# Attention over 16 batches on one core: where in a slot the next batch's normalised rows are transposed

**Profiler page.** The page is one execution under the profiler, slowest core; times in us unless marked ns, Lnnn a source line. Parts: engine busy times, 40 slices in busy tenths (PEclk is TensorE's granted clock), DMA queues, the critical chain, the costliest instruction groups (busy, mean ns, idle before and its releaser), DMA issues.

```text
span 4237.8 us, 87338 instructions
## 1 busy us (share of the span) xinstructions
PE 4097.2 (97%) x30720; PEld 2501.5 (59%) x30720; DVE 3063.8 (72%) x5662; ACT 2655.3 (63%) x4874; POOL 896.8 (21%) x1285
## 2 busy tenths in 40 slices
PE   5999999999999999999999999999999999999998
PEld 3665656556565565655656566565665656556664
DVE  6777767677676777767677676776767767677777
ACT  4766656566565665656656566565665656666664
POOL 3004022030221302213031130311203112031221
PEclk9999999999999999999999999999999999999999
DMA  3001010010100101001010000100001000010100
GB/s 137 1 1 61 1 42 21 5 58 1 44 19 10 53 1 44 19 29 34 1 47 16 31 31 1 49 14 34 29 1 49 14 34 29 2 48 14 38 14 21
DMA packets 56856, 116.39 MB, mean 27 GB/s; under 512 B 4768, under 2 KB 4768, under 8 KB 56352
## 3 DMA queue, kind: packets, MB, share of 16 engines
q1 hardware_dynamic: 56352, 109.86, 7.5%
HBM read 76.28 MB, written 33.55 MB: 26 GB/s over the span
## 4 chain that ended last, share of the span: by engine, by line
PE 94%; issue 3%; DVE 2%; ACT 1%; DMA 0%; POOL 0%; SPq 0%; ACTq 0%; DVEq 0%; POOLq 0%
PE ps_f L398 30%; PE ps_t L368 23%; PE ps_o L381 22%; PE ps_s L354 17%; PE ps_t L438 1%; ACT probs L733 1%; DVE probs L501 0%; ACT pt L721 0%; PE ps_s L398 0%; DVE ht_lo L521 0%; DVE ps_s L509 0%; DMA w_stage<-in_L_gnn_w_qkv 0%; DVE w_stage L687 0%; DVE o_t L532 0%; DVE w_part L652 0%
## 5 line engine op out<-in xcount | busy, mean ns | idle before, releaser
L721 ACT ACTIVATE pt<-ps_t 128x512 f32<-128x512 f32 x2048 | 1107.9, 594 | 1088.6 <-PE ps_t L368 1088.6
L509 DVE CUSTOM_DVE_ANT_0 ps_s<-ps_s,mask,score_scale 128x1024 f32<-128x1024 f32 x1024 | 1278.2, 1290 | 429.0 <-PE ps_s L354 423.2
L733 ACT ACTIVATE probs<-ps_s,neg_max 128x1024 f32<-128x1024 f32 x1024 | 1142.4, 1116 | 294.7 <-PE ps_t L368 276.8
L368 PE MATMUL ps_t<-ident,probs 128*128 128x128 f32 x8192 | 1110.5, 278 | 16.5 <-DVE ht_lo L521 5.9
L368 PEld LDWEIGHTS ps_t<-ident,probs 128*128 128x128 f32 x8192 | 913.8, 141 | 342.2 <-issue 277.2
L381 PE MATMUL ps_o<-pt,v 128*64 128x256 f32 x8192 | 996.8, 385 | 1.0 <-DVE ot_lo L516 1.0
L501 DVE TENSOR_SCALAR probs<-probs,inv_sum 128x1024 f32<-128x1024 f32 x1024 | 792.6, 774 | 35.8
L381 PEld LDWEIGHTS ps_o<-pt,v 128*64 128x64 f32 x8192 | 543.1, 136 | 393.8 <-issue 172.2
L499 DVE RECIPROCAL inv_sum<-row_sum 128x1 f32<-128x1 f32 x1024 | 167.9, 164 | 480.1 <-ACT probs L733 474.3
L354 PE MATMUL ps_s<-k_hi,q_lo 64*128 64x512 f16 x2048 | 400.0, 387 | 68.8 <-issue 66.4
L819 POOL TENSOR_TENSOR o_aff<-o_mv,eps 128x1 f32<-128x1 f32 x128 | 27.9, 218 | 1884.7 <-DVE o_mv L553 1884.7
(11 more groups left out here) (106 smaller groups left out, 3888.2 us busy)
## 6 DMA issues: line engine op xcount, KB each, us to landing
xt<-in_x SPq DMA_DIRECT2D x128, 256.0 KB, 2.8
w_stage<-in_x SPq DMA_DIRECT2D x32, 1024.0 KB, 6.5
out<-xt SPq DMA_DIRECT2D x120, 256.0 KB, 2.0
pt<-in_adj SPq DMA_DIRECT2D x2, 2048.0 KB, 10.1
w_stage<-in_L_gnn_w_qkv SPq DMA_DIRECT2D x4, 768.0 KB, 8.2
out<-w_stage SPq DMA_DIRECT2D x8, 256.0 KB, 2.0
v<-in_L_gnn_w_proj SPq DMA_DIRECT2D x1, 1024.0 KB, 14.6
bias_b<-in_L_gnn_b_proj SPq DMA_DIRECT2D x1, 256.0 KB, 14.7
```

The lines of the kernel that those rows point to most:

```text
L368: last = nc.tensor.transpose(ps_t[:, half, i, :], probs[:, h, t * P:(t + 1) * P], ident[:])
L509: nc.vector.tensor_tensor_reduce(ps_s[:, h, :], ps_s[:, h, :], mask[:, j, :], score_scale[:], HUGE, ALU.add, ALU.min, neg_max[:, h:h + 1]) ...
L721: nc.scalar.activation(pt[:, c, h, half * 4:half * 4 + 4, col:col + P], ps_t[:, half, :, :], ACT.Copy).then_inc(pt_ready, 1)
L733: nc.scalar.activation(probs[:, h, :], ps_s[:, h, :], ACT.Exp, bias=neg_max[:, h:h + 1], scale=-1.0, accum_out=row_sum[:, h:h + 1]).then_i ...
```

**Old kernel.**

- time, median of 3 runs: 4238.72 us (4236.01 to 4240.23)
- profiled execution: 4239.63 us, span 4237.8 us
- PE busy: 4097.2 us (97%)
- DVE busy: 3063.8 us (72%)
- ACT busy: 2655.3 us (63%)
- POOL busy: 896.8 us (21%)
- chain that ended last: PE 94%, issue 3%, DVE 2%, ACT 1%

**Reference program.**

```python
h = jnp.maximum(_layernorm(x), 0.0)
qkv = (h @ w_qkv).reshape(b, n, 3, H, hd).transpose(2, 0, 3, 1, 4)
q, k, v = (qkv[0], qkv[1], qkv[2])
attn = jnp.einsum('bhnd,bhmd->bhnm', q, k) * scale
attn = jnp.where(attn_mask[None, None] == 0, -jnp.inf, attn)
attn = jax.nn.softmax(attn, axis=-1)
o = jnp.einsum('bhnm,bhmd->bhnd', attn, v).transpose(0, 2, 1, 3).reshape(b, n, d)
o = o @ w_proj + b_proj
ln = (o - mu) * jax.lax.rsqrt(var + LN_EPS) * ln_gamma + ln_beta
out = x + o + ln
```

**Patch.** On TensorE the next batch's rows are transposed after both heads' transposes and both parts of the projection unit, ahead of the values. They now wait for the copies of head 1 instead of head 0. The wait for `ht` to be read moves from head 1's transposes in the same slot to head 0's in the next. ScalarE and VectorE take up the read-out at later places in their programs.

```diff
@@ TensorE, batch
                     scores(b, s)
+                    ht_before = None if last else HT_AT.get(s - 1)
                     if behind:
-                        transposes(g - 1, 0)
+                        transposes(g - 1, 0, None if ht_before is None else (b + 1) * TILES + ht_before + 1)
                     if here:
                         do(here[0], 0, 2, b + here[1], before, ps_f[:])
+                    if behind:
+                        transposes(g - 1, 1)
+                    if here:
+                        do(here[0], 1, 2, b + here[1], None, ps_f[:])
                     if ht is not None:
                         for i in range(2):
-                            pe.wait_ge(pt_ready, 2 * (2 * (g - 1)) + i + 1)
+                            pe.wait_ge(pt_ready, 2 * (2 * (g - 1) + 1) + i + 1)
                             h_transposes(b + 1, ht + i, x_next[:, ht + i, :], ps_t[:, i].rearrange("p a n -> p (a n)"))
-                        if here:
-                            do(here[0], 1, 2, b + here[1], None, ps_f[:])
-                        transposes(g - 1, 1, (b + 1) * TILES + ht + 1)
-                    else:
-                        if behind:
-                            transposes(g - 1, 1)
-                        if here:
-                            do(here[0], 1, 2, b + here[1], None, ps_f[:])
                     if here:
                         before = (here[0], b + here[1])
                     values_of(b, s, first)
@@ VectorE, batch
                     normalise(g, 0)
+                    normalise(g, 1)
                     if s in HT_AT and not last:
                         for i in range(2):
                             low_ht(b + 1, HT_AT[s] + i, ps_t[:, i].rearrange("p a n -> p (a n)"))
-                    normalise(g, 1)
@@ ScalarE, batch
                     exponential(g, 0)
-                    if s in HT_AT and not last:
-                        for i in range(2):
-                            high_ht(b + 1, HT_AT[s] + i, ps_t[:, i].rearrange("p a n -> p (a n)"))
                     exponential(g, 1)
                     if behind:
                         copy_transposed(g - 1, 1, j, chunk)
                     here = unit_at(s, first, last)
                     if here and here[0][0] == "qk":
                         high_qk(here[0], b + here[1], ps_f[:])
+                    if s in HT_AT and not last:
+                        for i in range(2):
+                            high_ht(b + 1, HT_AT[s] + i, ps_t[:, i].rearrange("p a n -> p (a n)"))
```

**Effect.** Run time stayed within half a per cent, up by 0.43%.

The changed kernel takes 4256.48 us (median of 6 runs, 4255.31 to 4257.8) against 4238.41 us for the kernel before (6 runs beside it). The ratio is 1.0043 with a 95% interval of 1.003 to 1.0055: 18 us slower.

The account below looks back on a forecast made before the run. The prediction took TensorE to bound the kernel: each slot with the next batch's transposes grows 0.35 us to 9.47, 1.13 us a batch, 17 us over 15 batches. It forecast 4256 us, between 4244 and 4266.

Parts of the forecast that it names:

- TensorE sets the length of a slot: Whole kernel: TensorE, busy 4097.2 of 4237.8 us, bounds it; a slot lasts as long as its TensorE chain; matmuls unchanged.
- The wait taken away: Before the values: the second head's transposes no longer wait for VectorE's two bank reads, 0.71 us from reads' end to values.
- The wait put in its place: Next batch's transposes wait for ScalarE's second-head copies, ending 6.88 us into the slot; values start at 7.59, 0.35 later.
- The slot's sum: Slots with transposes: 9.12 + 0.35 = 9.47 us; four take 37.88 against 36.75, 1.13 us more a batch, times 15, 17 us.
- The read-out has slack: Reading the transposed rows out falls under the values and next scores, where ScalarE and VectorE have slack; no second wait.
- The way to a faster kernel that was named: Hand-over from ScalarE to TensorE much under 0.71 us, or earlier copies: 0.5 us less a slot, about 4226 us; faster 0.09.

**Why the prediction was right.**

The main cause, shown by runs: in each of 60 slots TensorE waits in front of the next batch's transposes until ScalarE has copied head 1's transposed probabilities out of the same bank. In three of the four slots of a batch this wait holds the values back 0.35 us more than the wait on VectorE's reads that it replaced, in the third slot 0.09. The 60 slots took 568.1 us together in the trace instead of 550.9, which is 17.2 of the 17.9 us that the span grew. With nothing changed but ScalarE's order in those slots, the copies ahead of the second exponential, the kernel took 4205.9 us instead of 4256.48, and the 60 slots 518.4 us.

1. **TensorE sets the length of a slot.** The change keeps all 30720 matmuls, and TensorE's busy time moved from 4097.2 to 4091.4 us while the span grew by 17.9. Right: the loss is waiting and not more work.
2. **The wait taken away was worth something.** The forecast took it that the old order had the second head's transposes waiting for VectorE's two reads. With those reads put 0.35 us earlier in the kernel before, the slot shrank from 9.12 to 8.77 us and the kernel took 4212.23 us instead of 4238.63. Right, and it means that the change did remove a real wait.
3. **The wait put in its place is longer.** A slot needs 7.77 + 0.87 = 8.64 us when nothing waits (measured with ScalarE's copies moved ahead of the second exponential; 7.77 is a plain slot, 0.87 the eight transposes). The old order took 9.12 in three of the four slots of a batch, so it lost 0.48 there; the new order takes 9.47 and loses 0.83. The forecast took the end of the copies from a plain slot, 6.88 us after the scores start; the trace of the changed kernel has 6.87. It took 0.71 us from the last release to the values; the changed kernel has 2058.69 - 2057.97 = 0.72. The 0.71 had been read behind a release by VectorE and was carried over to one by ScalarE without a reason given, and it held. So 9.47 us a slot was forecast and 9.47 measured.
4. **The slot's sum carries over.** The forecast multiplied one slot by four and by 15 batches. Four slots went from 36.75 to 37.88 us, 1.13 us a batch and 17 us in 15 batches; 18 us were measured. The four slots before were not alike: the third took 9.38 us, because VectorE's mask started 1.95 us after the scores there instead of 1.67 and its two reads of the bank ended later too. The forecast took the four before as measured, and so this did not spoil it.
5. **The read-out has slack.** The forecast had ScalarE's and VectorE's later read-out of the transposed rows fall under the values and the next scores. In the changed kernel one more VectorE read in each of the 60 slots, ending the read-out 0.60 us later, left the kernel at 4257.11 us. Right; and with the rows' transposes moved behind the values, the read-out started 1.21 us later than in the changed kernel and the kernel took 4208.99 us. So a later read-out did not make the changed kernel slower.
6. **The way to a faster kernel that was named**, a much shorter hand-over or earlier copies, did not happen by itself. The hand-over was as long as before, and the copies stand behind the second exponential in ScalarE's program. That exponential writes over the probabilities which head 1's transposes read, and so it starts only when these are done. In slot 21 of the changed kernel head 1's transposes start 3.62 us after the scores and take 1.04 us in the records; the exponential starts at 4.70, released by them and not by VectorE's mask, and the copies, whose input was there by then, start only at 5.80, when it is done.

Why the place looked good and wasn't: the rows' transposes were moved to where TensorE has finished both projection parts, but the bank they need is released there by the last item of a ScalarE chain (exponential of head 0, exponential of head 1, copies). The wait they gave up depended on a chain that ended earlier, VectorE's reads at 6.53 us after the scores against the copies at 6.87. One place further back, behind the values, the same transposes cost almost nothing beyond themselves: 8.79 us a slot, against 8.64 with no wait at all.

How the trace of the changed kernel reads at the hand-over: one copy takes 594 ns on average, so the first of the two that start at 2056.90 ends at about 2057.49, and TensorE's transposes start at 2057.63, 0.14 us behind. The Trainium skill, "Perfetto Trace Analysis", section "DVE / Act Engine Instruction (TENSOR_ADD, Activation, etc)", says that the reported end of a ScalarE instruction is where it pushes its semaphore update, and that the update is visible to other engines later. The trace agrees, with that 0.14 us.

The Trainium skill, "TensorE: Matmul & The Clock Gate", Part 4 (PE-mode transpose), gives about 275 ns for a transpose of 128 x 128 in one kernel's context, measured there with bf16. The records of the rows' transposes, which are fp32 here and whose ends are modelled, come near, with 273 ns at the median. But eight of them lengthen a slot by only 0.87 us, since their records overlap (eight within 1.04 us). The duration of one is not its price on the path.

What stays open: putting VectorE's reads first gained 26.4 us and moving the transposes behind the values gained 29.6 against the kernel before. The traces place the greater part in the 60 slots: they took 550.9 us together before, 529.5 in the first of these runs and 527.4 in the second, 21.4 and 23.6 less. The spans are 25.4 and 29.0 us shorter, so 4.0 and 5.4 us were gained elsewhere. The last two slots of a batch and the first of the next hold more than that: 456.7 us in all before, 451.9 and 450.7 in these runs, while other slots lost a little. It is there that the granted clock falls to half (1.2 GHz) for some microseconds in most batches (0.51 on average from 566 to 572 us of the kernel before), and the mean granted clock of these two profiles was 0.992 and 0.991, against 0.990 before. But the changed kernel had 0.989 and took the same time outside its 60 slots as the kernel before (3577.7 against 3577.9 us from the first slot's start to the last's). So the clock isn't shown to be the cause of the rest.

**What to carry to other kernels.**

When work that borrows a shared bank is moved, price the place by the instruction that releases the bank there, and by where that instruction stands in its own engine's program, not by how free the moved work's engine looks. A slot of the same kernel without the moved work already shows when that release comes, and from it the end of the copies could be read to 0.01 us (6.88 us for 6.87). If the release is late, reordering the releasing engine (copies before the exponential: 50.6 us here) or letting independent work of the waiting engine go first (values before the transposes: 47.5 us here) can take the wait away.

**What had not been expected.**

The term that was removed was sizable too. Merely letting VectorE read the bank before it normalises head 0, in the kernel before, gave 26.4 us, more than the whole effect of the change. And in the page of the kernel before this wait hardly shows: its waits put only 5.9 us in 15 times on VectorE's `ht_lo` reads, while the 60 slots took 550.9 us there and only 518.4 where nothing waits, a loss of 32.5 us. Much of it stands under "issue" of the weight loads of the heads' transposes, without the name of a releaser (277.2 us in 639 times before, 228.0 in 520 after, about two fewer in each of the 60 slots). Weight loads overlap the matmuls, so these sums aren't the loss itself. The length of a slot beside that of a plain one, less the 0.87 us of its eight transposes, shows such a loss; the list of waits hardly does.
